# Ten steps of unread TensorE products between the end of the experts and the second batch's spread

### What does this kernel compute?

```python
for e in range(NUM_EXPERTS):                                   # first block, experts
    g = jnp.einsum('th,ih->ti', t, gate_proj[e])
    u = jnp.einsum('th,ih->ti', t, up_proj[e])
    oe = jnp.einsum('ti,hi->th', jax.nn.silu(g) * u, down_proj[e])
    out = out + comb[:, e:e + 1] * oe
...
h = _layernorm(x, axis=-1) * (1 + ca) + sa                     # second block
...
qkv = (x @ w_qkv.T).reshape(B, T, 3, H, D)
...
scores = jnp.einsum('bhtd,bhsd->bhts', q, k) * scale           # plus ALiBi, causal mask
num = 0.5 * (1.0 + scores * jax.lax.rsqrt(1.0 + scores * scores))
probs = num / (jnp.sum(num, axis=-1, keepdims=True) + eps)
out = jnp.einsum('bhts,bhsd->bhtd', probs, v)
```

### What does the change do?

A new stream F of ten steps, each of four 128x256 bf16 products of two constants (the identity and the mask) into one PSUM bank that nothing reads before it is written anew. Each step waits for the same signal as the last down product of the experts. In TensorE's order the letters F stand behind the last K: three, then two behind the next two C, one behind D and C, and four ahead of the four D that are the spread of batch 1. The first letter only starts the stream, so nine steps run there (two, two, one and four), and the tenth runs when the order is used up, behind all other work of TensorE. The orders of VectorE, ScalarE and GpSimd are not touched.

```diff
-WARM, KEEP = 24, 10
+WARM, KEEP, STIR = 24, 10, 10
...
 TENSOR_ORDER = (
...
-    "KKKKKKCKKCKCKKCKKKKKKKCKKKCCKKKKKCCKKKKCKKKKKKKKKCCDCDDCCCCDDDDCCDDDCDCCDDDDDCDDDCDDDCDDDDDDCCDD"
+    "KKKKKKCKKCKCKKCKKKKKKKCKKKCCKKKKKCCKKKKCKKKKKKKKKFFFCCFFDCFDDCCCCFFFFDDDDCCDDDCDCCDDDDDCDDDCDDDCDDDD"
+    "DDCCDD"
 )
...
+        def pe_stir(pe):
+
+            for _ in range(STIR):
+                yield
+                pe.wait_ge(*hidden_ready(B - 1, NCH))
+                for _ in range(4):
+                    pe.matmul(bank[6][:, 0:T], identb[:, :], maskb[:, :, :].rearrange("p k q -> p (k q)"),
+                              start=True, stop=True, skip_group_check=True)
+
...
             interleave(TENSOR_ORDER, {"P": pe_prepare(pe), "A": pe_a(pe, 0), "B": pe_a(pe, 1), "K": pe_k(pe),
-                                      "C": pe_c(pe, 0), "D": pe_c(pe, 1), "W": pe_weights(pe)})
+                                      "C": pe_c(pe, 0), "D": pe_c(pe, 1), "W": pe_weights(pe), "F": pe_stir(pe)})
```

### What does the profiler show before the change?

The page is one execution under the profiler, slowest core; times in us unless marked ns, Lnnn a source line. Parts: engine busy times, 40 slices in busy tenths (PEclk is TensorE's granted clock), DMA queues, the critical chain, the costliest instruction groups (busy, mean ns, idle before and its releaser), DMA issues.

```text
span 221.2 us, 4377 instructions; the slowest of 8 cores (217.1 to 221.2 us)
## 1 busy us (share of the span) xinstructions
PE 186.1 (84%) x1657; PEld 148.2 (67%) x1657; DVE 144.0 (65%) x444; ACT 109.5 (50%) x251; POOL 67.3 (30%) x91
## 2 busy tenths in 40 slices
PE   7977885599858999999999999999995687798661
PEld 5764652367535678999998999999994336355340
DVE  3225789448794378975447784758356675878973
ACT  2013861368217562235442334444878447898062
POOL 8801499703526600117310010000002611343111
PEclk9998899979996999999999999999999666999997
DMA  5999302201400400001100000000000000000001
GB/s 86 302 311 341 126 11 84 52 0 47 138 20 36 145 0 0 4 0 42 56 0 3 0 3 1 1 3 0 3 0 0 3 0 0 0 3 4 1 0 47
DMA packets 4853, 10.37 MB, mean 47 GB/s; under 512 B 608, under 2 KB 2016, under 8 KB 4704
## 3 DMA queue, kind: packets, MB, share of 16 engines
q1 hardware_dynamic: 4832, 10.09, 15.3%
HBM read 9.82 MB, written 0.26 MB: 46 GB/s over the span
## 4 chain that ended last, share of the span: by engine, by line
PE 59%; DVE 12%; POOL 9%; ACT 8%; DMA 4%; issue 3%; SPq 2%; POOLq 0%; DVEq 0%; ACTq 0%
PE bank L949 12%; PE bank L926 7%; PE bank L927 7%; PE bank L928 7%; DMA x_in<-in_L_attn_x 4%; PE bank L688 3%; PE bank L816 3%; PE bank L708 3%; DVE probs L1407 2%; PE bank L765 2%; POOL hidden L480 2%; POOL silu_g L474 2%; PE bank L833 1%; ACT w_down L594 1%; PE bank L777 1%
## 5 line engine op out<-in xcount | busy, mean ns | idle before, releaser
L639 ACT ACTIVATE silu_g<-bank 128x256 f32<-128x256 f32 x64 | 24.5, 386 | 41.1 <-PE bank L928 38.7
L926 PE MATMUL bank<-tt_hi,gu_hi 128*128 128x256 f32 x128 | 39.5, 308 | 0.5 <-DVE hidden L1361 0.5
L1361 DVE TENSOR_TENSOR hidden<-silu_g,bank 128x256 f32<-128x256 f32 x64 | 26.0, 417 | 20.8 <-ACT silu_g L639 20.6
L927 PE MATMUL bank<-tt_lo,gu_hi 128*128 128x256 f32 x128 | 35.8, 279 | 0.0
L928 PE MATMUL bank<-tt_hi,gu_lo 128*128 128x256 f32 x128 | 35.7, 279 | 0.0
L949 PE MATMUL bank<-w_down,hidden 128*128 128x128 f32 x256 | 34.4, 276 | 0.2
L949 PEld LDWEIGHTS bank<-w_down,hidden 128*128 128x128 f32 x256 | 31.4, 191 | 0.8 <-issue 0.5
L443 POOL TENSOR_SCALAR_AFFINE_SELECT probs<-probs 128x256 f32<-128x256 f32 (+1 forms) x24 | 13.1, 553 | 59.8 <-DVE probs L1407 59.8
L495 POOL TENSOR_TENSOR gu_lo<-ratio,gu_hi 128x512 fp32r<-128x512 f32 x16 | 20.4, 1288 | 25.5 <-ACT gu_hi L646 25.3
L926 PEld LDWEIGHTS bank<-tt_hi,gu_hi 128*128 128x128 f32 x128 | 24.2, 189 | 1.7 <-issue 1.2
L927 PEld LDWEIGHTS bank<-tt_lo,gu_hi 128*128 128x128 f32 x128 | 24.2, 189 | 0.2
(11 more groups left out here) (246 smaller groups left out, 378.6 us busy)
## 6 DMA issues: line engine op xcount, KB each, us to landing
ratio<-in_gu SPq DMA_DIRECT2D x16, 256.0 KB, 2.8
w_down<-in_L_ffn_down_proj SPq DMA_DIRECT2D x1, 2048.0 KB, 17.7
probs<-in_wd SPq DMA_DIRECT2D x3, 512.0 KB, 7.2
late<-in_late SPq DMA_DIRECT2D x1, 679.5 KB, 11.1
ratio<-in_wmod_b SPq DMA_DIRECT2D x1, 640.0 KB, 12.8
x_in<-in_L_attn_x SPq DMA_DIRECT2D x2, 128.0 KB, 8.2
out<-x_a SPq DMA_DIRECT2D x2, 128.0 KB, 1.9
ratio<-in_wmod_a SPq DMA_DIRECT2D x1, 128.0 KB, 6.7
```

The lines of the kernel that those rows point to most:

```text
L639: act.activation(silu_g[:, c % 2, :], GU[i][c % len(GU[i])][:, 0:T], ACT.Silu).then_inc(silu_done.of(i), 1)
L926: pe.matmul(dst, gu_hi[:, n, c, :], tt_hi[i][:, :], start=True, stop=False, skip_group_check=True)
L927: pe.matmul(dst, gu_hi[:, n, c, :], tt_lo[i][:, :], start=False, stop=False, skip_group_check=True)
L1361: dve.tensor_tensor(hidden[:, (i * NCH + c) % HIDDEN, :], silu_g[:, c % 2, :], GU[i][c % len(GU[i])][:, T:2 * T], ALU.mult).then_inc(hidde ...
```

### What were the times without the change?

| | us |
|---|---|
| time, median of 3 (lowest to highest) | 222.57 (222.08 to 223.43) |
| the profiled execution | 222.93 |
| span of its slowest core (core 5) | 221.2 |
| spans of all cores | 217.1 to 221.2 |
| TensorE busy on core 5 | 186.1 (84%) |
| VectorE, ScalarE, GpSimd busy on core 5 | 144.0, 109.5, 67.3 |
| granted TensorE clock, mean of core 5 | 0.946 |

### What did the forecast say?

TensorE was not taken as short behind the experts; its waits and half clock cost time. Of 3.0 us at stake (1.4 product, 1.6 spread), still-dropping cores win about 1.6; counting 2.2 off gave 220.4 us, range 218.5 to 222.6.

### What happened to the run time?

New time over old: 0.9925, so faster.

The changed kernel takes 221.69 us (median of 20 runs) against 222.81 us of the kernel before in the same comparison. The ratio is 0.9925, with a 95% interval of 0.9901 to 0.9949: faster by 0.75%, about 1.7 us. The two medians are 1.1 us apart. (Two of the 20 runs, in which one die ran at a lower clock, are left out of the ratio but not of the median.) The profiled execution took 220.57 us, with a span of 218.8 us on its slowest core and 215.8 to 218.8 us on all cores. The mean granted clock of core 5 went from 0.946 to 0.957.

What follows compares the result with a forecast made beforehand.

Steps and rivals of the forecast that it cites:

- the two places: Gaps behind the experts and ahead of the spread: half clock slows the q, k, v product and spread, 3.0 us at stake.
- the clock is at 0.50 when TensorE comes back: Behind both gaps, the granted clock was said to be 0.50 on TensorE's return, running two long pieces at half speed.
- the q, k, v product would give back 1.4 us: Second batch's q, k, v product, behind the first gap: 2.93 us would become about 1.5 at full clock.
- cores which still drop: First gap: they pay double for three steps around the layernorm, about 1.2 us late, yet win most of 1.4 us.
- the sum: Product 1.4 plus spread 1.6 us, 3.0 in all; still-dropping cores win about 1.6, others up to 3.0; 2.2 counted.
- the second drop: Clock fall at the 2.42 us gap ahead of the spread; should go on every core, as core 7 kept 1.00.
- the spread would be worth 1.6 us on every core: Second batch's spread: 3.45 us would become about 1.8; nearly full ScalarE and VectorE let only a part through.
- The strongest way to the slower side: All cores stay at half clock through the q, k, v product; added steps delay 1.3 and 1.0 us, giving 224.9 us.

### Why was the prediction right in its main mechanism and off in its sizes?

The main cause of the measured 0.75%: at the end of the experts TensorE used to stand still for 3.30 us, its clock fell to 1.2 GHz soon after it had come back, and the second batch's q, k, v product took 2.93 us. The added products keep or bring back the 2.4 GHz before that product, or just as it begins, and it then takes 1.46 to 1.68 us. With the same steps at the same places but 2 columns wide, the product stayed at 2.93 us (2.60 on one core) and the kernel at 1.0001 of its old time; with the gap filled to 0.25 us no core dropped there, and each took 45.7 instead of a mean 48.5 us from the value products behind the gap to its end.

The forecast was 220.4 us, 2.2 us less, with 218.5 to 222.6 as the range and 0.49 for faster by over 1%. It came out at 221.69 us, inside the range, with 1.7 us less by the ratio (1.1 by the medians) and within 1%, where a gain of over 1% had been given the better chance. Step by step:

- That the clock, and not the amount of work, is what the two places lose: right, by the two runs just named for the first, and for the second by the spread, which took 3.45 us at half clock and 1.96 at full.
- That the clock is at 0.50 when TensorE comes back: wrong behind the first gap. There the values still ran at full clock (0.64 us, as on cores that never dropped), and on core 5 the clock fell near 173.5 us, over 1 us after TensorE had come back at 172.15. Its window (clock third from the end) in the kernel before:

```profile
172.00:174.00 2.00, 1.18 (x17) 0.51 (x17) 0.83 (x5) 0.60 (x1) 1.02 (x3) 0.91 0.00 0
```

  So the price of the gap falls on what runs later, the turn and the product, as the forecast had it.
- That the q, k, v product would give back 1.4 us: right as a duration (2.93 to 1.46 on core 5, 1.47 less).
- That cores which still drop would start the product about 1.2 us late, be back at full clock sooner and win most of the 1.4 us: right in kind, off in size. The three steps around the turn (two ahead of it, one behind it) run at 1.2 GHz there, and the product starts 0.9 us later (176.48 - 172.04 = 4.44 behind the values, against 175.66 - 172.15 = 3.51). It ends only 0.5 us earlier. Leaving the three steps out is still worse: in a profiled execution seven of eight cores then ran the product slowly, and the mean core took 47.7 instead of 46.5 to 46.9 us.
- What the sum missed: another 0.9 us comes behind the product. ScalarE's order has score work of batch 0 ahead of the copy of batch 1's bf16 parts, and at half clock that score product came late: it started 2.5 us behind the end of the q, k, v product before (178.59 to 181.10) and 1.6 us after (177.94 to 179.52). Among what lies between are 16 value products, on core 5 before and then after:

```profile
178.95 1.49 PE L810 MATMUL bank<-rows,v_aug 128*9 128x256 f32 x16
...
178.08 0.86 PE L811 MATMUL bank<-rows,v_aug 128*9 128x256 f32 x16
```

  ScalarE on core 5 before (start, us; in brackets the idle time and what ended it):

```profile
181.52 0.60 ACT L594 ACTIVATE ratio<-bank 128x512 f32<-128x512 f32 x1 [1.85 <-PE bank L765]
182.02 1.14 ACT L604 ACTIVATE ratio<-ratio 128x512 f32<-128x512 f32 x2
183.06 1.01 ACT L544 ACTIVATE stack<-stack 128x256 bf16<-128x256 bf16 x3
```

  and after, where the same copy starts 1.6 us earlier though the product ended only 0.7 us earlier on the clock of the trace:

```profile
179.95 0.60 ACT L595 ACTIVATE ratio<-bank 128x512 f32<-128x512 f32 x1 [0.82 <-PE bank L766]
180.44 1.14 ACT L605 ACTIVATE ratio<-ratio 128x512 f32<-128x512 f32 x2
181.48 1.02 ACT L545 ACTIVATE stack<-stack 128x256 bf16<-128x256 bf16 x3
```

- That the second drop would go on every core: right, 16 of 16 in two profiled executions.
- That the spread would be worth 1.6 us on every core, of which only a part would come through to the end: over-sized twice. The spread does shrink from 3.45 to 1.96 us (1.8 had been counted), but VectorE's first copy of its results waits for only a part of it, starting 1.11 us behind the start of the spread at full clock (core 1, 184.20) and 1.92 us at half clock (core 5, 186.05), and from there to the scores it is 3.55 us on both. The first scores behind the spread, before, on core 1 (spread at full clock) and then on core 5 (at half clock):

```profile
187.75 0.59 PE L765 MATMUL bank<-q_t,k_t 128*128 128x512 bf16 x2 [1.04 <-DVE q_t L1198]
...
189.60 0.59 PE L765 MATMUL bank<-q_t,k_t 128*128 128x512 bf16 x2 [0.37 <-DVE q_t L1198]
```

  They start 4.66 us behind the start of the spread on core 1 (183.09) and 5.47 us on core 5 (184.13), so 0.8 of the 1.5 us stay. And four of the eight cores had the spread at full clock already, with nothing to win, as the forecast had seen on core 7. With the four steps ahead of the spread alone, the ratio was only 0.9959.
- That the clock could fall once more further down has no term in the sum. With the change, 5 of 16 cores dropped near microsecond 205 and gave 1.2 us back. In one profiled execution, where four cores did, this takes away what the four steps ahead of the spread had won in the mean: 46.9 us a core with the full change, 46.9 without the four steps, with ratios of 0.9921 and 0.9924 on the same chip. (In the other, with one such core, the mean was 46.5 us.) Why only cores that had dropped in the first gap do it is open.
- The strongest way to the slower side (all cores drop and stay low, 224.9 us) didn't occur: where a core dropped, the added products had it back at full clock before the q, k, v product or in its first part (1.46 to 1.68 us instead of 2.93).

On core 5 the terms add up: 0.5 (product) + 0.9 (behind it) + 1.5 (spread) - 0.7 (given back behind the spread, 33.6 to 34.3 us to the end) = 2.3 us of 49.05 - 46.76. The mean core won 2.0 us in one profiled execution and 1.6 us in the other. The metric takes the slowest of eight, and one that drops in the first gap and again late takes 48.0 us, as much as half of the cores took before.

A gap of the same length, 2.43 us, let the clock fall on 9 of 16 cores and not on 7. The Trainium skill, "TensorE: Matmul & The Clock Gate", section "What's actually happening", says that the window of the monitor behind the clock runs freely and isn't reset by the start of a kernel, so that the point of a change varies from run to run. By that, a gap of this length can come out differently on cores that are otherwise alike; the trace agrees, though no run shows the monitor itself, with 45.7 and 46.8 us from the value products to the end on cores 3 and 5 of one execution.

### What carries over to other kernels?

A wait of TensorE of 2 to 3 us can cost nothing by itself, as here, where the values wait for GpSimd with the gap filled or not; but look at the granted clock and the duration of what runs behind it, on all cores and not only the slowest: half of the cores may lose there and half not, and only the first half has something to win. Fill the whole gap rather than a quarter of it, with products that stand where TensorE waits anyway; steps that can delay the next needed product cost double on a core whose clock has already fallen (eight products took 1.91 instead of 1.04 us). Then follow the cores to the end of the trace: with the change a drop came up elsewhere, near the end, and work on the other engines may hold the rest.

### What did the runs show of the hardware that was not expected?

- The stretch from the values behind the first gap to the end of the span falls into groups: about 45.7 us with no drop, 46.8 us with a healed one, 48.0 us with a healed and a late one (and 47.7 to 48.3 us with an unhealed first one), 49.1 us with both old ones; with a drop ahead of the spread and none or a healed one before it, 46.5 or 47.2 us. Most of what differs between cores in these 46 to 49 us is the clock.
- The length of a gap of about 2.4 us doesn't decide whether the clock falls. Ahead of the spread it did so on 4 of 8 cores before, and on 7 of 8 where the three steps around the turn had been added and the four ahead of the spread had not; whether the work around it or chance makes that difference, eight cores each don't tell. Nor does the clock have to fall inside the gap: behind the first one it fell over 1 us after TensorE had come back on core 5.
- Products of 2 columns hold nothing: 40 of them at the places of the full ones left the kernel at 1.0001.
